# Second graph's sort with its keys parted between SBUF and PSUM, one-hots from PSUM, and an adding scatter

**Profiler page.** The page is one execution under the profiler, slowest core; times in us unless marked ns, Lnnn a source line. Parts: engine busy times, 40 slices in busy tenths (PEclk is TensorE's granted clock), DMA queues, the critical chain, the costliest instruction groups (busy, mean ns, idle before and its releaser), DMA issues. The chain is left out here.

```text
span 8362.9 us, 48755 instructions
## 1 busy us (share of the span) xinstructions
PE 2172.5 (26%) x10310; PEld 1843.9 (22%) x10310; DVE 3651.4 (44%) x7508; ACT 1974.1 (24%) x3168; POOL 6097.1 (73%) x6330
## 2 busy tenths in 40 slices
PE   1440000000220000000013000000000899999974
PEld 1330000000220000000013000000000788888863
DVE  5676666443444333343434434343433723322346
ACT  1111212122332222221224212121221422222222
POOL 5777777777677777777766777777776777777761
PEclk9999999999965555555557555555555999999987
DMA  5555555566666666666666666666666943323348
GB/s 168 187 191 203 205 204 204 204 210 210 231 211 208 212 205 215 205 215 206 213 217 214 215 206 214 206 212 208 210 211 214 281 109 74 81 74 74 74 121 249
DMA packets 590695, 1583.16 MB, mean 189 GB/s; under 512 B 136696, under 2 KB 377188, under 8 KB 551780
## 3 DMA queue, kind: packets, MB, share of 16 engines
q1 hardware_dynamic: 307092, 896.86, 29.4%
q0 software_dynamic: 281888, 669.59, 27.9%
q10 hardware_dynamic: 1584, 15.48, 0.5%
HBM read 820.50 MB, written 760.96 MB: 189 GB/s over the span
## 5 line engine op out<-in xcount | busy, mean ns | idle before, releaser
L995 POOL DMA_INDIRECT acc<-feature_table,staged_indices x4608 | 4415.7, 958 | 1466.3 <-issue 1365.3
L1130 DVE SCALAR_TENSOR_TENSOR ps<-ps,keep_within_node,acc 128x256 f32<-128x256 f32 x4692 | 2310.1, 492 | 3296.4 <-DMA acc<-feature_table,staged_indices 2770.8
L915 ACT COPY acc<-ps 128x1024 f32<-128x1024 f32 x787 | 796.9, 1013 | 3215.9 <-DVE ps L1130 3215.9
L1454 POOL DMA_INDIRECT acc<-attention_table,idx x1024 | 1009.4, 986 | 312.0 <-issue 311.7
L1042 PE MATMUL ps<-work,carry_from_partition 128*128 128x256 f32 x4 | 2.4, 713 | 3948.6 <-ACT work L915 3948.6
L1042 PEld LDWEIGHTS ps<-work,carry_from_partition 128*128 128x128 f32 x4 | 1.0, 312 | 3949.4 <-ACT work L915 3949.4
L915 ACT COPY work<-ps 128x1024 f32<-128x1024 f32 x386 | 390.7, 1012 | 1522.8 <-DVE ps L1130 1522.8
L1539 PE MATMUL ps<-work 128*128 128x256 f32 x3136 | 703.5, 380 | 9.0 <-ACT work L1602 8.7
L1550 PE MATMUL ps<-work,onehot 128*128 128x256 f32 x3136 | 702.9, 380 | 9.9 <-DMA work<-L_ffn_W_in 9.9
L1539 PEld LDWEIGHTS ps<-work 128*128 128x128 f32 x3136 | 597.2, 191 | 91.6 <-ACT work L1602 10.1
L1550 PEld LDWEIGHTS ps<-work,onehot 128*128 128x128 f32 x3136 | 596.9, 190 | 91.5 <-issue 10.0
(11 more groups left out here) (366 smaller groups left out, 2989.9 us busy)
## 6 DMA issues: line engine op xcount, KB each, us to landing
unning_features_of_edges<-acc SPq DMA_DIRECT2D x195, 2048.0 KB, 7.7
unning_features_of_edges<-work SPq DMA_DIRECT2D x96, 2048.0 KB, 7.7
acc<-feature_table,staged_indices POOLq DMA_INDIRECT x4608, 2.8
expert_rows<-acc SPq DMA_DIRECT2D x196, 256.0 KB, 2.3
onehot<-feature_table SPq DMA_DIRECT2D x147, 256.0 KB, 4.4
feature_table<-acc SPq DMA_DIRECT2D x98, 256.0 KB
work<-expert_rows SPq DMA_DIRECT2D x22, 1024.0 KB, 7.8
acc<-expert_rows SPq DMA_DIRECT2D x17, 1024.0 KB, 6.9
```

The source lines that it names most:

```text
L915: nc.scalar.copy(sums_out[slot][:, 4 * j:4 * j + w].rearrange("p c f -> p (c f)"), ps[:, b:b + 2].rearrange("p a f -> p (a f)")[:, 0:w * D ...
L995: nc.gpsimd.indirect_dma_start(out=rows_in[r][:, k], out_offset=None, in_=table, in_offset=bass.IndirectOffsetOnAxis(ap=staged[:, r, k:k + ...
L1130: nc.vector.scalar_tensor_tensor(state[k % HELD], state[(k - 1) % HELD if k else before], keep1[:, c + k:c + k + 1], rows_in[r][:, k], ALU ...
L1454: nc.gpsimd.indirect_dma_start(out=rows[:, i % 2, c], out_offset=None, in_=gat_table, in_offset=bass.IndirectOffsetOnAxis(ap=idx[1][:, sta ...
```

**Old kernel.**

| what | value |
|---|---|
| three runs | 8366.63, 8374.06, 8365.44 us |
| the profiled execution's own time | 8364.74 us |
| its span | 8362.9 us |
| GpSimd (POOL) busy | 6097.1 us, 73% of the span |
| VectorE (DVE) busy | 3651.4 us, 44% |
| ScalarE (ACT) busy | 1974.1 us, 24% |
| TensorE (PE) busy | 2172.5 us, 26% |
| gathers of line 995 (POOL) | 4608, 4415.7 us busy, 958 ns each |
| sums of line 1130 (DVE) | 4692, 2310.1 us busy, 492 ns each |
| chain of waits that ended last | POOL 31%, issue 10%, DVE 2%, PE 1%, DMA 1% |

**Reference program.**

```python
def _gcn_layer(x, src, dst, norm, W, b, n_nodes):     # three of them, gelu between
    h = x @ W
    msg = h[src] * norm[:, None]
    return jax.ops.segment_sum(msg, dst, num_segments=n_nodes) + b

# the second graph: edge_index (2, 131072), unsorted
e = jax.nn.leaky_relu(a_src[src] + a_dst[dst], negative_slope=0.2)
e_max = jax.ops.segment_max(e, dst, num_segments=M)
ee = jnp.exp(e - e_max[dst])
denom = jax.ops.segment_sum(ee, dst, num_segments=M)
agg = jax.ops.segment_sum(h[src] * (ee / (denom[dst] + 1e-16))[:, :, None], dst, num_segments=M)
out = out + g[..., None] * (gelu(x @ W1[ei] + b1[ei]) @ W2[ei] + b2[ei])   # four experts
```

**Modification.** The sort's exchanges took both partners from SBUF. Now the lower partners' keys of a step lie in one half of an SBUF area and the higher partners' keys in a PSUM bank; a step is four operations, each on a quarter of the 1024 keys, that write the lower and the higher partners of the next step to their two places. The keys that TensorE turned lie in PSUM, and their lower half is copied to SBUF first. The one-hots compare with an iota in float32 in PSUM instead of one in bfloat16 in SBUF, and the one for the low bits and the one for the high bits are now two pieces, so that the generator has 65 pieces more. In all three layers the leading rows are no longer gathered, added to on VectorE and scattered, but the carry is scattered with an adding DMA.

```diff
--- before.py
+++ after.py
@@ -285,6 +285,88 @@
+        def exchange_parted(low, high, d, to, d_next):
+            for t, op in enumerate((ALU.min, ALU.max)):
+                if d_next is None:
+                    ins = nc.vector.tensor_tensor(to.rearrange("p (g t d) -> p g t d", t=2, d=d)[:, :, t], low, high, op)
+                    continue
+                for side in range(2):
+                    if d_next < d:
+                        n = d // 2 // d_next
+                        a, b = (v.rearrange("p g (s u r) -> p g s u r", u=2, r=d_next)[:, :, :, side] for v in (low, high))
+                        w = to[side].rearrange("p (g t s r) -> p g t s r", t=2, s=n, r=d_next)[:, :, t]
+                    else:
+                        n = d_next // 2
+                        assert d == 1
+                        a, b = (v.rearrange("p (g u s) r -> p g u (s r)", u=2, s=n)[:, :, side] for v in (low, high))
+                        w = to[side].rearrange("p (g s t) -> p g s t", s=n, t=2)[:, :, :, t]
+                    ins = nc.vector.tensor_tensor(w, a, b, op)
+            return ins
+        def parted_halves(v, d):
+            v = v.rearrange("p (g t d) -> p g t d", t=2, d=d)
+            return v[:, :, 0], v[:, :, 1]
...
+        def sort_keys_parted(dve, link, whole, parts, turned_ps, C, low, bits, flips, t, s_turn, s_back):
+            depth = C.bit_length() - 1
+            turned, n = 0, 0
+            here = None
+            def step(halves, d, d_next):
+                nonlocal here, n
+                to = whole if d_next is None else parts[n % 2]
+                link(exchange_parted(halves[0], halves[1], d, to, d_next))
+                here, n = to, n + 1
+            compact = lambda d: tuple(v.rearrange("p (g d) -> p g d", d=d) for v in here)
+            for k in range(1, depth + 1):
+                d = 1 << (k - 1)
+                if k == 1:
+                    mid = whole.rearrange("p (g w) -> p g w", w=4)[:, :, 2:4]
+                    link(nc.vector.tensor_scalar(mid, mid, -1.0, None, ALU.mult))
+                elif k < depth:
+                    for side in range(2):
+                        mid = here[side].rearrange("p (g t r) -> p g t r", t=2, r=d)[:, :, 1 - side]
+                        ins = nc.vector.tensor_scalar(mid, mid, -1.0, None, ALU.mult)
+                    link(ins)
+                else:
+                    nc.vector.tensor_scalar(t[:, 0:1], bits[:, 0:1], -2.0, 1.0, ALU.mult, ALU.add)
+                    link(nc.vector.tensor_scalar(t[:, 1:2], bits[:, 0:1], 2.0, -1.0, ALU.mult, ALU.add))
+                    for side in range(2):
+                        ins = nc.vector.tensor_scalar(here[side], here[side], t[:, side:side + 1], None, ALU.mult)
+                    link(ins)
+                for j in range(k - 1, -1, -1):
+                    d_next = 1 << (j - 1) if j else None if k == depth else 1 << k
+                    step(parted_halves(whole, 1) if k == 1 else compact(1 << j), 1 << j, d_next)
+                    yield
+            for k in range(7):
+                link(nc.vector.tensor_scalar(whole, whole, flips[:, k:k + 1], None, ALU.mult))
+                for top in (k, depth - 1):
+                    dve.sem_inc(s_turn, 1)
+                    turned += 1
+                    yield
+                    dve.wait_ge(s_back, turned)
+                    for j in range(top, -1, -1):
+                        d_next = 1 << (j - 1) if j else None
+                        if j == top:
+                            lower_half, higher = parted_halves(turned_ps, 1 << j)
+                            low_here = low.rearrange("p (g d) -> p g d", d=1 << j)
+                            link(nc.vector.tensor_copy(low_here, lower_half))
+                            step((low_here, higher), 1 << j, d_next)
+                        else:
+                            step(compact(1 << j), 1 << j, d_next)
+                        yield
+        def turn_whole(pe, whole, turned_ps, C, s_turn, s_back):
+            for turned in range(14):
+                pe.wait_ge(s_turn, turned + 1)
+                for j in range(C // P):
+                    mm = nc.tensor.transpose(turned_ps[:, j * P:(j + 1) * P], whole[:, j * P:(j + 1) * P], ident[:])
+                mm.then_inc(s_back, 1)
...
-                self.keys = [area(C), area(C)]
-                self.upper = area(C // 2)
+                self.keys, spare_keys = area(C), area(C)
+                self.parts = [(spare_keys[:, j * (C // 2):(j + 1) * (C // 2)], ps[:, 6 + j, 0:C // 2]) for j in range(2)]
+                self.turned = ps[:, 4:6].rearrange("p a f -> p (a f)")
+                self.low_keys = area(C // 2)
...
-                turn_keys(pe, self.keys, COLS2, self.s_turn, self.s_back, 4)
+                turn_whole(pe, self.keys, self.turned, COLS2, self.s_turn, self.s_back)
...
+                iota_ps = ps[:, 6, 0:P]
+                yield
+                link(nc.vector.tensor_copy(iota_ps, iota_rep[:, :, 0]))
                 dve.sem_inc(self.s_used, 2)
                 for h in range(C // U):
                     yield
                     dve.wait_ge(self.s_used, h + 1)
                     at = slice(h * U, (h + 1) * U)
-                    nc.vector.tensor_tensor(lo[h % 2], iota_rep[0:P],
+                    nc.vector.tensor_tensor(lo[h % 2], iota_ps.unsqueeze(2).broadcast_to([P, P, U]),
                                             lo16[:, at].unsqueeze(1).broadcast_to([P, P, U]), ALU.is_equal)
-                    nc.vector.tensor_tensor(hi[h % 2], iota_rep[0:P, 0:NB],
+                    yield
+                    nc.vector.tensor_tensor(hi[h % 2], iota_ps[:, 0:NB].unsqueeze(2).broadcast_to([P, NB, U]),
                                             hi16[:, at].unsqueeze(1).broadcast_to([P, NB, U]),
                                             ALU.is_equal).then_inc(self.s_hot, 1)
                 yield
                 yield
                 dve.wait_ge(self.s_cnt, 1)
                 link(nc.vector.tensor_copy(cnt, ps[:, 5, 0:NB]))
-                yield from sort_keys(dve, link, self.keys, C, self.upper, self.bits, self.flips, t,
-                                     self.s_turn, self.s_back, 4)
-                ki = sorted_in(self.keys, C).bitcast(I32)
+                yield from sort_keys_parted(dve, link, self.keys, self.parts, self.turned, C, self.low_keys, self.bits,
+                                            self.flips, t, self.s_turn, self.s_back)
+                ki = self.keys.bitcast(I32)
...
-                nc.gpsimd.indirect_dma_start(
-                    out=run_fix, out_offset=None, in_=sums_dram,
-                    in_offset=bass.IndirectOffsetOnAxis(ap=fix_at[:, 0:1], axis=0)).then_inc(s_fixin, 16)
                 pool.wait_ge(s_fixd, 1)
                 nc.gpsimd.indirect_dma_start(
                     out=sums_dram, out_offset=bass.IndirectOffsetOnAxis(ap=fix_at[:, 0:1], axis=0),
-                    in_=run_fixed, in_offset=None).then_inc(s_fixout, 16)
+                    in_=run_fixed, in_offset=None, compute_op=ALU.add).then_inc(s_fixout, 16)
...
-                dve.wait_ge(s_fixin, 16 * (l + 1))
-                nc.vector.tensor_tensor(run_fixed, ps[:, 0, 0:D], run_fix, ALU.add).then_inc(s_fixd, 1)
+                nc.vector.tensor_copy(run_fixed, ps[:, 0, 0:D]).then_inc(s_fixd, 1)
```

More of the change, by code:

```diff
@@ L369, in on_vector @@
                 yield
-                link(nc.vector.tensor_scalar(self.keys[0].bitcast(I32), src_i, KEY_BASE, None, ALU.bitwise_or))
+                link(nc.vector.tensor_scalar(self.keys.bitcast(I32), src_i, KEY_BASE, None, ALU.bitwise_or))
                 lo, hi = hot_tiles(P)
+                iota_ps = ps[:, 6, 0:P]
+                yield
+                link(nc.vector.tensor_copy(iota_ps, iota_rep[:, :, 0]))
                 dve.sem_inc(self.s_used, 2)
@@ L839, in build @@
         selfs = spare[:, 0:4 * 2 * D].rearrange("p (r a f) -> p r a f", r=4, a=2)
-        run_fix, run_fixed = spare[:, 8 * D:9 * D], spare[:, 9 * D:10 * D]
+        run_fixed = spare[:, 9 * D:10 * D]
         sums_rows = sums_dram[0:E1P].rearrange("(p c) f -> p c f", p=P)
@@ L863, in build @@
         s_sums = [ctx.enter_context(nc.semaphore(f"node_sums_in{r}")) for r in range(4)]
-        s_fixin, s_fixout = ctx.enter_context(nc.semaphore("gnn_fix_rows_in")), ctx.enter_context(nc.semaphore("gnn_fix_rows_out"))
+        s_fixout = ctx.enter_context(nc.semaphore("gnn_fix_rows_out"))
         def layer(l, s_stored=None):
```

**Predicted.** GpSimd's row gathers, issued one after another, were taken to set the first graph layer's pace. From 8366.6 us, 51 us for undisturbed gathers and 17 us for the leading rows were subtracted: 8299 us, range 8284 to 8324.

**Outcome.** Faster: a run takes 0.77% less time than it did.

The changed kernel took 8301.95 us, the median of four runs (8295.53 to 8314.71), against 8366.03 us (8364.48 to 8374.06): a ratio of 0.9923, 95% interval 0.9911 to 0.9935. It is 64 us faster.

The account below looks back on a forecast made before the run.

Parts of the forecast that it names:

- the operand's place: First layer: sums of L1130, one operand in PSUM, cost gathers nothing; rewritten operations, both in SBUF, should lose nearly all their cost.
- this term: First graph layer's gathers, lengthened beside VectorE's one-hots and sorts: 57 us lost in all, minus 51 us expected.
- VectorE's extra work: First layer, each turn of four columns: 4.3 us or less, inside 5.0 us of gathers, so off the path.
- The large one-hot: VectorE, first layer: loses its double rate (1.215 us for 2048 elements), estimated at 2.3 us.
- The rival: First layer's one-hots: PSUM broadcast at half rate, VectorE 5.9 us a turn, kernel near 8400 us; slower given 0.04.
- the adding scatter: Each of three layers' ends: leading rows' gather and wait go, landing perhaps 0.5 us later; minus 6 us each, 17 together.

**Why the prediction was right.**

- **The cause.** The kernel became 64 us faster because in the first graph layer GpSimd's gathers, which set the pace, no longer wait for VectorE. A gather that started while VectorE compared or exchanged with both operands in SBUF waited until that operation ended: before, 196 gathers did so, 53.3 us in all. After the change 372 gathers started under the same kinds of operation with one operand in PSUM, and none waited. The first layer's gathers took 1979.3 us before and 1924.5 us after, 54.8 us less and the greater part of the gain. With the old sort alone put back they took 29.2 us longer and the kernel 8331.0 us, with the old one-hots alone 27.5 us longer and 8320.6 us, against 8302.0 us for the whole change.
- **That the operand's place is what counts** was inferred before from the sums of line 1130, which read one operand from PSUM and ran beside undisturbed gathers. It is shown by one edit: with the one-hots' iota in SBUF instead of PSUM, and their number and duration the same, the kernel took 8488.4 us, 186 us more, and single gathers lasted 2.62 instead of 0.95 us.
- **The size of this term** was 51 us in the prediction: 57 us of gather time above 0.945 us each, of which 6 us were left to a few negations that still go from SBUF to SBUF. It came to 54.8 us: 59.9 us before, of which 5.1 us stayed. The windows with their mean duration of a gather carried it nearly to the microsecond, without a model of how the wait arises.
- **VectorE's extra work** stayed off the path, as predicted. The large one-hot was estimated at 2.3 us and took 2.28. The rows named for the estimate (0.49 us for 256 elements, 0.68 us for 512) give 1.84 us by a straight line and 2.7 us in proportion, so that it came out to 0.02 us is luck, but nothing hung on it: at 2.7 us too the turn would have fitted. In the changed kernel a turn of four columns takes 4.35 us of the 5.0 that four gathers leave. VectorE's busy time rose by 139 us and cost nothing. The rival, a broadcast from PSUM at half the rate and 8400 us, did not come.
- **The term that was mis-sized** is the adding scatter. The prediction said that each of three layers saves 6 us, 17 in all: 6.4 us of gather and wait, less 0.5 us for a later landing, for which no row stood. The traces show 6.9 us in all after the last stores have landed. Two things failed. The wait of 5.38 us was the longest of three; with its issue the removed gather had cost 4.0, 3.6 and 6.3 us. And the adding scatter is dearer than a plain one: from its start to the next gather it took 4.1, 4.2 and 6.9 us instead of 2.7 us, which gives back 7.1 of 14.0 us. With the leading rows gathered again and scattered without addition the trace showed 7.6 us more at these places (4.6 us when counted from the last gather's end), and the kernel took 8317.0 us, 15 us more than the changed one; these 15 us are not explained beyond that, since the runs of either kernel spread over 18 or 19 us.
- **The sum** of 8299 us came within 3 us of the 8302 us measured partly by luck: the gathers gave 4 us more than forecast and the scatter 10 us less, 54.8 + 6.9 = 61.7 us in the traces against 51 + 17 = 68 us. The mechanism of the large term was right; the small one was sized at more than twice its worth.

**What to carry to other kernels.**

Where GpSimd's indirect DMAs set the pace, look at the mean and the median duration of one in each stretch: a mean above an unmoved median says that a few of them wait, and the other engine's timeline says for what. A VectorE operation with two operands from SBUF beside them should read one from PSUM even if it becomes longer, as long as VectorE has room. Operations with one operand count too: the few negations that stayed in SBUF held five of five gathers that started under them. Where PSUM has no room, shorter operations (four of 0.42 us instead of two of 0.68 us cost 11 instead of 29 us here) lose less than long ones. Take the price of a step that runs three times from all three times, not from one.

**What the runs showed of the hardware that was not expected.**

- The wait depends on when a gather starts, not on how long the two run side by side: a gather that started 0.41 us before a one-hot and ran beside it lasted 0.95 us as ever, one that started 0.26 us into a one-hot lasted 1.77 us. The wait ended 0.13 us before the end of the operation's record in nearly all of the 196 cases.
- VectorE gives way a little where both start together. With the sort's four operations a step all in SBUF, 24 gathers started 0.01 to 0.03 us after such an operation of 0.42 us: none of them was longer, and the operation took 0.47 to 0.48 us.
- The loss is not in proportion to the busy time. One-hots of 1.2 and 1.0 us at the double rate cost the first layer 27.5 us; the same one-hots at 2.3 and 1.8 us, still with two SBUF operands, cost 190.5 us.
- An indirect scatter with addition keeps GpSimd busy for 1.62 us instead of 1.00, and its landing took 3.9 us in two cases and 6.6 us in one, where the plain one landed in 2.4 us in the three layers before the change and in 2.4, 2.4 and 3.6 us when it was put back. The third layer's end was the longest with either (9.0 us before, 6.9 us after, 8.9 us with the plain one back); what makes it longer stays open.
